# Softmax times V with the probabilities as the stationary operand, and the attention transposed on TensorE

### What is the reference?

```python
def attention(q, latent_kv, Wq, Wkv_expand, Wout):     # q: layernorm(x)
    qp = q @ Wq.T
    k, v = jnp.split(latent_kv @ Wkv_expand.T, 2, axis=-1)
    ...                                                 # heads: 16 of 16 columns
    scores = jnp.einsum('bhqd,bhkd->bhqk', qh, kh) * inv_sqrt_d
    scores = jnp.where(causal, scores, jnp.finfo(scores.dtype).min)
    attn = jax.nn.softmax(scores, axis=-1)
    out = jnp.einsum('bhqk,bhkd->bhqd', attn, vh)
    return out.transpose(0, 2, 1, 3).reshape(b, sq, H) @ Wout.T

x = x + attention(layernorm(x), ctx, ...)
x = x + experts(layernorm(x))
```

### What does the change do?

The probabilities become the stationary operand (128 x 64 for one head pair and one sequence) and VBD the moving one. VBD gets two more columns, of ones, for each head pair, so that the denominators come out with the product: 16 matmuls a block with 34 columns each in place of 16 with 64 columns for the product and 16 for the denominators. The result has tokens on partitions; the reciprocal is of 128 x 16, the multiplication broadcasts it over 16 features and writes attn. TensorE transposes attn in two pieces at the head of the next step, ScalarE copies it to attnT, and the projection waits for this copy.

```diff
-PVW = 2 * HD
+PVW = 2 * HD + 2
...
-        pvT_ps = ps[:, 5, 0:D].rearrange("p (c t) -> p c t", c=KC)
-        denT_ps = ps[:, 5, D:2 * D].rearrange("p (c t) -> p c t", c=KC)
+        aT_ps = ps[:, 5, 0:D].rearrange("p (c t) -> p c t", c=KC)
+        pv_ps = ps[:, 5, 0:HP * PVW].rearrange("p (h c) -> p h c", h=HP)
...
@@ transpose_p
-                            pe.wait_ge(an_ready, i)
+                            pe.wait_ge(attnT_ready, i)
@@ times_v
-                        for c in range(KC):
-                            for r in range(4):
-                                t = pe.matmul(pvT_ps[32 * r:32 * r + 32, c, seq], VBD[:, b, 4 * c + r, :],
-                                              PT[:, 2 * r + c, seq], start=True, stop=True)
-                            for r in range(4):
-                                t = pe.matmul(denT_ps[32 * r:32 * r + 32, c, seq], halves[:, :],
-                                              PT[:, 2 * r + c, seq], start=True, stop=True)
+                        for t_ in range(HP):
+                            r, c = t_ // 2, t_ % 2
+                            hp = 4 * c + r
+                            t = pe.matmul(pv_ps[seq, hp, :], PT[:, t_, seq], VBD[:, b, hp, :], start=True, stop=True)
                     t.then_inc(pv_made, 1)
 
+            def transpose_attn(i):
+                if there(i):
+                    pe.wait_ge(an_ready, i + 1)
+                    for c in range(KC):
+                        t = pe.transpose(aT_ps[:, c, :], attn[:, 4 * c:4 * c + 4, :, :], ident[:, :])
+                    t.then_inc(attnT_made, 1)
@@ project_out
-                    pe.wait_ge(an_ready, i + 1)
+                    pe.wait_ge(attnT_ready, i + 1)
@@ TensorE's step
                 transpose_xh(i)
                 transpose_h2(i - 3, (n + 1) % NR)
+                transpose_attn(i - 2)
                 project_k(i, n % 2)
@@ ScalarE
+            def copy_attnT(i):
+                if there(i):
+                    act.wait_ge(attnT_made, i + 1)
+                    act.wait_ge(wo_made, i)
+                    act.copy(attnT[:, :, :], aT_ps).then_inc(attnT_ready, 1)
...
                 copy_h2T(i - 3)
+                copy_attnT(i - 2)
                 exponentials(i - 1)
@@ VectorE, setup
+            dve.memset(VBD[0:SEQ, :, :, 2 * HD:2 * HD + 1], 1.0).then_inc(setup, 1)
+            dve.memset(VBD[SEQ:P, :, :, 2 * HD + 1:PVW], 1.0).then_inc(setup, 1)
@@ divide
-                    dve.reciprocal(rden, denT_ps).then_inc(rden_ready, 1)
+                    rd = rden.rearrange("p (h a) -> p h a", h=HP)
+                    dve.reciprocal(rd, pv_ps[:, :, 2 * HD:PVW]).then_inc(rden_ready, 1)
                     dve.wait_ge(rden_ready, i + 1)
-                    dve.wait_ge(wo_made, i)
-                    dve.tensor_tensor(attnT[:, :, :], pvT_ps, rden, ALU.mult).then_inc(an_ready, 1)
+                    dve.wait_ge(attnT_made, i)
+                    dve.tensor_tensor(attn[:, :, :, :], pv_ps[:, :, 0:2 * HD].rearrange("p h (a d) -> p h a d", a=2),
+                                      rd.unsqueeze(3).broadcast_to([P, HP, 2, HD]), ALU.mult).then_inc(an_ready, 1)
```

More of the change, by code:

```diff
@@ L95, in build @@
         WE = sb("WE", [P, KC, W8])
-        wide = sb("wide", [P, NP * 2 * ROWP])
+        wide = sb("wide", [P, 4 * D + 2 * KC * P + 2 * HP * PVW])
         SM = sb("SM", [P, 4, 4, SEQ])
@@ L126, in build @@
         qT = operand(D).rearrange("p (c t) -> p c t", c=KC)
-        attn = operand(D)
-        rden = attn.rearrange("p (c t) -> p c t", c=KC)
+        attn = operand(D).rearrange("p (h a d) -> p h a d", h=HP, a=2)
         kM = operand(2 * KC * P).rearrange("p (a t) -> p a t", a=2 * KC)
@@ L164, in build @@
         ln1, ln2, rstd1, rstd2, eps, one, shift1 = cut(1), cut(1), cut(2), cut(1), cut(1), cut(1), cut(2)
-        mx = cut(NH)
-        halves = cut(2 * HD)
+        mx, rden = cut(NH), cut(NH)
         top, posf = cut(8), cut(8)
@@ L236, in build @@
         zeroed = sem("zeroed")
-        SETUP = 16
+        SETUP = 15
         setup = sem("setup")
@@ L241, in build @@
          v_ready, q_made, q_ready, s_made, mx_ready, sm_ready, p_ready, pt_made, pt_ready, pv_made, rden_ready,
-         an_ready, wo_made, x1_ready, stats2_done, var2_ready, ln2_done, rstd2_ready,
+         an_ready, attnT_made, attnT_ready, wo_made, x1_ready, stats2_done, var2_ready, ln2_done, rstd2_ready,
          h2_ready, h2T_made, h2T_ready, g8_made, top_ready, rep_ready, mask_ready, idx_ready,
@@ L248, in build @@
                 "v_ready q_made q_ready s_made mx_ready sm_ready p_ready pt_made pt_ready pv_made rden_ready "
-                "an_ready wo_made x1_ready stats2_done var2_ready ln2_done rstd2_ready "
+                "an_ready attnT_made attnT_ready wo_made x1_ready stats2_done var2_ready ln2_done rstd2_ready "
                 "h2_ready h2T_made h2T_ready g8_made top_ready rep_ready mask_ready idx_ready "
@@ L960, in _ @@
             dve.memset(padding[:, D + 2:D + 3].bitcast(U16), NOWHERE).then_inc(padding_ready, 1)
-            dve.memset(VBD[:, :, :, :], 0.0).then_inc(setup, 1)
-            dve.memset(halves[:, :], 0.0).then_inc(zeroed, 1)
+            dve.memset(VBD[:, :, :, :], 0.0).then_inc(zeroed, 1)
             dve.memset(eps, LN_EPS).then_inc(setup, 1)
@@ L967, in _ @@
             dve.wait_ge(zeroed, 1)
-            dve.memset(halves[0:SEQ, 0:HD], 1.0).then_inc(setup, 1)
-            dve.memset(halves[SEQ:P, HD:2 * HD], 1.0).then_inc(setup, 1)
+            dve.memset(VBD[0:SEQ, :, :, 2 * HD:2 * HD + 1], 1.0).then_inc(setup, 1)
+            dve.memset(VBD[SEQ:P, :, :, 2 * HD + 1:PVW], 1.0).then_inc(setup, 1)
             dve.wait_ge(consts_in, 16)
```

### What did one profiled run look like?

The page is one execution under the profiler, slowest core; times in us unless marked ns, Lnnn a source line. Parts: engine busy times, 40 slices in busy tenths (PEclk is TensorE's granted clock), DMA queues, the critical chain, the costliest instruction groups (busy, mean ns, idle before and its releaser), DMA issues.

```text
span 916.7 us, 27828 instructions
## 1 busy us (share of the span) xinstructions
PE 799.2 (87%) x7923; PEld 655.4 (71%) x7924; DVE 596.6 (65%) x1922; ACT 445.3 (49%) x1379; POOL 563.5 (61%) x582
## 2 busy tenths in 40 slices
PE   5888888888888896699999999999999999817767
PEld 4666766666666674588888888888888888615555
DVE  3698888888888897644454545445454544536776
ACT  3667777676776763233343343434434343423452
POOL 0057777767777777757777767777777777740000
PEclk9999999999999997699999999999999999959998
DMA  5357787753333223656666666666664466349996
GB/s 152 108 178 213 224 220 215 210 157 118 124 114 113 101 101 108 191 172 202 197 201 206 203 195 207 200 204 201 207 207 110 104 194 210 126 178 422 422 421 274
DMA packets 98663, 176.68 MB, mean 193 GB/s; under 512 B 18496, under 2 KB 75200, under 8 KB 92992
## 3 DMA queue, kind: packets, MB, share of 16 engines
q1 hardware_dynamic: 66368, 100.57, 36.0%
q0 software_dynamic: 27648, 71.42, 22.5%
q10 hardware_dynamic: 4608, 4.20, 1.3%
HBM read 95.11 MB, written 85.45 MB: 197 GB/s over the span
## 4 chain that ended last, share of the span: by engine, by line
PE 51%; DVE 24%; issue 10%; DMA 9%; SPq 2%; DVEq 1%; ACT 1%; POOL 0%; POOLq 0%; ACTq 0%
PE ps L684 15%; PE ps L660 15%; PE ps L646 8%; DVE wide L1021 5%; DMA WGU<-results 4%; DVE small L1007 4%; PE ps L673 4%; DVE X L1313 2%; PE ps L714 2%; DMA X<-in_x_dram 2%; DMA wide<-dispatch 1%; DVE X L1062 1%; DVE small L996 1%; DVE small L1068 1%; DMA results<-eo,attnT 1%
## 5 line engine op out<-in xcount | busy, mean ns | idle before, releaser
L947 POOL DMA_INDIRECT results<-eo,attnT x320 | 316.7, 990 | 108.3 <-issue 96.1
L932 POOL DMA_INDIRECT dispatch<-H,small x256 | 246.2, 962 | 143.2 <-issue 135.8
L1238 DVE COPY PT<-ps 128x512 f32<-128x512 f32 x160 | 110.6, 691 | 97.2 <-PE ps L660 85.9
L684 PE MATMUL ps<-WD,SM 64*128 x640 | 161.1, 393 | 2.7 <-ACT eo L877 2.7
L660 PE MATMUL ps<-WGU,PT 128*128 x1280 | 158.1, 277 | 0.9 <-DVE SM L1270 0.8
L660 PEld LDWEIGHTS ps<-WGU,PT 128*128 128x128 f32 x1280 | 150.9, 194 | 2.0 <-issue 2.0
L869 ACT COPY SM<-ps 64x256 f32<-64x256 f32 x160 | 58.6, 366 | 170.0 <-PE ps L684 169.2
L684 PEld LDWEIGHTS ps<-WD,SM 64*128 64x128 f32 x640 | 114.5, 188 | 32.8 <-issue 18.7
L1270 DVE TENSOR_TENSOR SM<-SM,ps 128x128 f32<-128x128 f32 x160 | 46.0, 288 | 109.4 <-ACT SM L862 80.3
L877 ACT COPY eo<-ps 128x512 f32<-128x512 f32 x160 | 94.1, 588 | 5.5 <-DMA results<-eo,attnT 3.1
L646 PE MATMUL ps<-ident,wide 128*128 128x128 f32 x640 | 89.9, 284 | 6.0 <-DVE PT L1238 4.6
(11 more groups left out here) (193 smaller groups left out, 1288.1 us busy)
## 6 DMA issues: line engine op xcount, KB each, us to landing
wide<-dispatch SPq DMA_DIRECT2D x320, 129.2 KB
WGU<-results SPq DMA_DIRECT2D x32, 1024.0 KB, 15.8
WGU<-in_wgu_dram SPq DMA_DIRECT2D x8, 1024.0 KB
dispatch<-padding SPq DMA_DIRECT2D x41, 129.2 KB
results<-eo,attnT POOLq DMA_INDIRECT x320
X<-in_x_dram SPq DMA_DIRECT2D x32, 128.0 KB
WD<-in_wd_dram SPq DMA_DIRECT2D x8, 512.0 KB
dispatch<-H,small POOLq DMA_INDIRECT x256
```

The costliest lines, as they stand in the source:

```text
L684: n = pe.matmul(ps[:, 6 + v, t * D:(t + 1) * D], hTs[:, v, t, :], WD[0:I, expert(u + v, t), :], start=True, stop=True)
L932: pool.indirect_dma_start(dispatch, bass.IndirectOffsetOnAxis(posi[:, r, k:k + 1], 0), rows16[:, r, 0:HALVES], None).then_inc(dispatched[r ...
L947: pool.indirect_dma_start(results, bass.IndirectOffsetOnAxis(result_at[:, u, t:t + 1], 0), eo[:, u % NP, t, :], None, bounds_check=TOKENS ...
L1238: dve.tensor_copy(xTs[:, u % 2, :, :, :], ps[:, u % 2, :].rearrange("p (t k r) -> p t k r", t=2, k=KC)).then_inc(xT_ready, 1)
```

### How fast was the old version?

| | |
|---|---|
| time, median of 3 | 922.57 us |
| the profiled execution's time | 918.87 us |
| its span, first to last instruction | 916.7 us |
| mean granted TensorE clock | 0.959 of full speed |
| clock between 100 and 300 us | 0.99 |
| busy share of the span: TensorE, VectorE, ScalarE, GpSimd | 87%, 65%, 49%, 61% |
| busy between 100 and 300 us (200 us): TensorE | 176.08 us |
| the same: VectorE | 177.24 us |
| the same: ScalarE | 141.10 us |
| the same: GpSimd | 143.93 us |

### What did the forecast say?

VectorE set the old 10.66 us step; afterwards a loop through divide and transposes (3.4 + 0.35 + 6.85 + 0.05 = 10.65 us) would, less 0.1 to 0.15 us over 31 steps, 4 to 5 us: 918 us, range 902 to 933.

### Did it help?

The kernel now needs 2.1% more time.

The changed kernel takes 940.5 us (median of 4 runs, 938.03 to 941.69), the kernel before 921.0 us beside it: ratio 1.021, 95% interval 1.0171 to 1.0249. It is slower by 19.5 us. The profiled execution has a span of 935.9 us.

The account below looks back on a forecast made before the run.

Parts of the forecast that it names:

- That the transposes close a loop of about the old period: Attention step: transpose_attn near the head of TensorE's step waits for VectorE's divide, closing a loop of 10.65 us.
- How long the loop is, and which way it closes: Attention step: 3.4 us to the divide's end, 0.35 signal and transposes, 6.85 L454 to scores' end, 0.05 signal back: 10.65.
- That TensorE stays at full clock: TensorE in the attention steps: unsaid assumption; its work of 9.45 us a step was to become 9.7 to 10.4.
- The way to slower that the prediction named: Products with V in one column half: 32 short passes at 80 ns, 2.6 us; period 11.0, end 934 us; slower 0.26.
- the bounds set for TensorE's work: TensorE in an attention step: work of 9.45 us becomes perhaps 9.7 to 10.4 us.
- The reciprocal: VectorE in each attention step: 16 elements a lane instead of 256 make 1.75 us into about 0.2.

### Why was the prediction wrong?

The prediction said 918 us, a small gain, with a range up to 933; the kernel took 940.5 us against 921.0. The main cause is TensorE's clock. The change makes TensorE wait 0.8 to 1.0 us in each step for VectorE's divide, ahead of the new transposes of attn, and after that wait the granted clock falls to half (1.2 GHz) in 9 of 31 steps, about every third, which makes such a step 12.5 us long instead of 10.84. With three of project_k's four products computed once more in that wait, and nothing else changed, the slow steps vanish and the kernel takes 927.8 us. The rest is a loop through divide and transposes that is longer than the forecast had it: at full clock a step takes 10.8 us, 10.6 before.

- **That the transposes close a loop of about the old period.** Right, and it is why the 1.5 us taken from VectorE bring nothing. With the transposes moved behind project_k on TensorE, and their copy behind the exponentials on ScalarE, the step is 9.9 us and the kernel takes 895.05 us. So the divide's gain was there, and its place in the order cost it.
- **How long the loop is, and which way it closes.** This step failed. The prediction added up 10.65 us, back to the row maximum through projection, transposes of the probabilities and scores, and then took 0.1 to 0.15 us off the period for overlaps. At full clock the step is 10.8 us, so 0.27 us more than it counted with, about 8 us in 31 steps. The chain goes by the router instead: VectorE's order has the routing of an older block, which waits for the gates, ahead of the additions and the row maximum. From the gates to the row maximum VectorE needs 3.7 us, and the row maximum so starts 0.46 us after the scores are done. VectorE's load had fallen, its order had not.
- **That TensorE stays at full clock.** The step that failed and cost most, unsaid: every term of the sum was taken from rows at 1.00. Nine of 31 steps ran at 0.86, 1.66 us longer each, 14.9 of the 22.3 us by which the phase grew. In the kernel before, VectorE set the pace and hid the one fall of the clock in the middle of the phase: the two steps that it touched, at 0.94 and 0.90, took 11.06 and 10.42 us. In the changed kernel project_k, project_q and the router lie in the loop, right behind the wait, where the clock is low. By the Trainium skill, TensorE: Matmul & The Clock Gate, section "What's actually happening", the throttled clock is the default and activity releases it. The traces agree in direction: with the transposes moved back and next to no pauses of TensorE the clock was 1.00 in every step, with a wait of 1.26 us a step it was 0.75 in 26 of 31.
- **The way to slower that the prediction named.** It wasn't the one. It priced the 32 short passes of the product with V at up to 80 ns, 2.6 us. They took 1.85 us, (1.85 - 0.225) / 31 = 52 ns from one to the next, 0.75 us more than the 1.1 us of before, inside the bounds set for TensorE's work: 10.04 us, predicted 9.7 to 10.4. What these passes cost does not set the time: ordered so that successive ones write alternating halves of the output partitions, and with the wait filled, they took 1.13 us and the step, at full clock, was still 10.8 us. The Trainium skill, TensorE: Matmul & The Clock Gate, section "LDWEIGHTS (loading the stationary operand)", has a load take the number of columns over 1.2, in ns. By it 64 columns are 53 ns, an estimate beside the 52 ns of the trace.
- **The reciprocal.** Predicted at about 0.2 us, measured at 0.248 us; VectorE's busy time in a step fell from about 9.4 to 7.8 us.

My first explanation fell too: that the clock is lower because TensorE does more. Three runs speak against it. With the short passes in alternating halves, less TensorE work but a longer wait, the changed kernel took 1002.62 us. With the transposes moved back, no wait, it took 895.05 us at full clock. And the kernel before with project_k computed twice, 0.6 to 0.7 us more of busy TensorE in each step, kept its clock at 1.00 in all but two of 31 intervals (931.62 us).

The split of the loss, by runs: with the wait filled the ratio to the kernel before is 1.0078, with the alternating short passes and the wait filled 1.0033, unfilled it is 1.021, each to within 0.4 points. So the clock costs 1.3 to 1.8%, 12 to 16 us, and all else 0.3 to 0.8%. That is less than the loop alone: with the wait filled the 31 intervals are 11.2 us longer than before (335.2 against 324.03), but what follows them is 4 us shorter.

What stays open: why a wait lowers the clock in one step and not in the next, and why hardly ever in the kernel before. There TensorE waits 1.0 to 1.5 us in nearly every step at the scores. The first line shows such a wait, a whole microsecond without a matmul, and the clock at 1.00 (columns: stretch, length, busy time of TensorE, weight loads, VectorE, ScalarE and GpSimd, clock, DMA share, GB/s).

```profile
202.00:203.00 1.00, 0.00 (x0) 0.00 (x0) 0.93 (x7) 0.23 (x2) 0.10 (x1) 1.00 0.36 128
```

```profile
288.42 0.60 PE L486 MATMUL ps<-causalb,identb 128*128 128x256 bf16 x4 [1.51 <-DVE X L1062]
```

The second line is the wait ahead of its one fall between 45 and 340 us: the clock halved 0.6 us behind it. So pauses go ahead of the falls there as well. In the kernel before, project_k, project_q, the router and the projection come between the short products and the wait; in the changed kernel the wait follows the short products of V and transposes directly. That the neighbourhood of the wait decides is possible, but it was only argued: no run moved a wait without changing its length, and where a wait falls in time against the falls before it was not varied by itself either.

### What carries over to other kernels?

Taking work from the busiest engine brought nothing here, because its result was at the same time asked for earlier in another engine's order. Place a new dependent piece behind work that needs nothing from it (here one line each on TensorE and ScalarE, 940.5 to 895.05 us). Look at the granted clock step by step before pricing TensorE's work. A wait in the loop may cost twice: for itself, and for the clock behind it. A pause that can't be moved can be worth filling with useless products, 927.8 against 940.5 us.

### What did the runs show of the hardware?

- With a wait of 0.8 to 1.0 us in each step the clock fell to half for about 3.4 us in 9 of 31 steps; with 1.26 us a step it was at half for 6.8 us a step in 26 of 31. Waits of 1.0 to 1.5 us at another place, in the kernel before, had one such fall in 28 steps.
- A 32-pass group of 34 columns with alternating output halves leaves 29 ns between passes, (1.13 - 0.23) / 31, against 52 ns in one half.
- At half clock the records of 128-column fp32 products lengthen: project_q took 2.08 us instead of 1.16.
- A reciprocal from PSUM takes 1747 ns for 256 elements a lane and 248 ns for 16; a multiplication of 256 takes 424 ns.
